# The last 64 rows of a down product stacked over 128 rows, a scan output product padded to 128 rows, and a multiplication on VectorE instead of GpSimd

## The edit

The last 64 columns of h, once coded, are rescaled twice into both halves of a 128-wide group (`twice`), so their transpose carries the same 64 rows in both halves. The same is done for the down weights, and of those the lower partitions keep the high part and the upper partitions are overwritten with the low part. One matmul over 128 rows then gives high by high plus high by low, and a second one takes the low part of h against the same operand. The scan's states stand in a buffer of 128 rows of which 112 are zero, and its output product runs over all 128. The multiplication of h by the reciprocal scale goes from GpSimd to VectorE. The lists of calls of all four engines are reordered.

```diff
-        cT, dskip = params[0:NS, cols["c_t"]], params[:, cols["d_skip"]]
+        cT, dskip = params[:, cols["c_t"]], params[:, cols["d_skip"]]
...
-        delta, dBx, dA, hs = (sb(n, [NS, T, P]) for n in ("delta", "dBx", "dA", "hs"))
+        delta, dBx, dA = (sb(n, [NS, T, P]) for n in ("delta", "dBx", "dA"))
+        hs = sb("hs", [P, T, P])
...
+            def twice(quantised, code, scale):
+                b0, b1 = FULL * P // BLK, FF // BLK
+                return nc.gpsimd.tensor_tensor(blocks(quantised[:, FF:FC * P]), blocks(code[:, FULL * P:FF].bitcast(BF16)),
+                                               per_block(scale[:, b0:b1], b1 - b0), ALU.mult)
...
-            def f_y(i):                    # GpSimd
-                pool.wait_ge(f_inv_done, scale_count(n, part))
-                nc.gpsimd.tensor_tensor(blocks(h[:, s, at]), blocks(h[:, s, at]), per_block(hinv[:, s, b0:b1], b1 - b0),
-                                        ALU.mult).then_inc(f_y_done, 1)
...
-                nc.gpsimd.tensor_tensor(blocks(hq[:, s, at]), blocks(hk[:, s, at].bitcast(BF16)),
-                                        per_block(hs1[:, s, b0:b1], b1 - b0), ALU.mult).then_inc(f_q_done, 1)
+                last = nc.gpsimd.tensor_tensor(blocks(hq[:, s, at]), blocks(hk[:, s, at].bitcast(BF16)),
+                                               per_block(hs1[:, s, b0:b1], b1 - b0), ALU.mult)
+                if part == 1:
+                    last = twice(hq[:, s], hk[:, s], hs1[:, s])
+                last.then_inc(f_q_done, 1)
...
-            nc.gpsimd.memset(hq[:, :, FF:FC * P], 0.0).then_inc(pad_set, 1)
-            for k in range(N_GU, N_W):
-                nc.gpsimd.memset(wst[k][:, FF:FC * P], 0.0).then_inc(pad_set, 1)
+            nc.gpsimd.memset(hs[:], 0.0).then_inc(hs_zeroed, 1)
...
             def w_lo(i):
                 whole, high, low = w_at(i)
                 dve.wait_ge(w_copied, i + 1)
+                if i >= 2 * N_GU and i % 2:
+
+                    n = FULL - HT_GROUPS[1][0]
+                    nc.vector.scalar_tensor_tensor(low[:, 0:n], whole[:, 0:n], UP_Q, high[:, 0:n].bitcast(F32), ALU.mult,
+                                                   ALU.subtract)
+                    low, whole, high = high[REST:P, n], whole[REST:P, n], high[REST:P, n]
                 nc.vector.scalar_tensor_tensor(low, whole, UP_Q, high.bitcast(F32), ALU.mult, ALU.subtract).then_inc(w_lo_done, 1)
...
+            def f_y(i):                    # VectorE
+                dve.wait_ge(f_inv_done, scale_count(n, part))
+                nc.vector.tensor_tensor(blocks(h[:, s, at]), blocks(h[:, s, at]), per_block(hinv[:, s, b0:b1], b1 - b0),
+                                        ALU.mult).then_inc(f_y_done, 1)
...
                 for c in range(*HT_GROUPS[j]):
-                    rows = P if c < FULL else REST
-                    for k, (left, right) in enumerate(((hT_hi, wd_hi), (hT_hi, wd_lo), (hT_lo, wd_hi))):
-                        last = nc.tensor.matmul(DN[:, 0:D], left[0:rows, n % DEPTH, c], right[0:rows, c], start=(c == 0 and k == 0),
-                                                stop=(c == FC - 1 and k == 2))
+                    terms = ((hT_hi, wd_hi), (hT_hi, wd_lo), (hT_lo, wd_hi)) if c < FULL else ((hT_hi, wd_hi), (hT_lo, wd_hi))
+                    for k, (left, right) in enumerate(terms):
+                        last = nc.tensor.matmul(DN[:, 0:D], left[:, n % DEPTH, c], right[:, c], start=(c == 0 and k == 0),
+                                                stop=(c == FULL and k == 1))
```

More of the change, by code:

```diff
@@ L313, in w_q @@
                 pool.wait_ge(w_scale_done, k + 1)
-                nc.gpsimd.tensor_tensor(blocks(wst[k][:, 0:n]), blocks(wk[k][:, 0:n].bitcast(BF16)),
-                                        per_block(wscale[:, k, 0:nb], nb), ALU.mult).then_inc(w_q_done, 1)
-            def f_y(i):
-                n, part = divmod(i, 2)
-                s, at = n % DEPTH, PARTS[part]
-                b0, b1 = at.start // BLK, at.stop // BLK
-                pool.wait_ge(f_inv_done, scale_count(n, part))
-                nc.gpsimd.tensor_tensor(blocks(h[:, s, at]), blocks(h[:, s, at]), per_block(hinv[:, s, b0:b1], b1 - b0),
-                                        ALU.mult).then_inc(f_y_done, 1)
+                last = nc.gpsimd.tensor_tensor(blocks(wst[k][:, 0:n]), blocks(wk[k][:, 0:n].bitcast(BF16)),
+                                               per_block(wscale[:, k, 0:nb], nb), ALU.mult)
+                if k >= N_GU:
+                    last = twice(wst[k], wk[k], wscale[:, k])
+                last.then_inc(w_q_done, 1)
             def a_sg():
@@ L402, in _ @@
             f_q(2)
[L403 removed]
             f_q(3)
[L405 removed]
             f_q(4)
+            f_q(5)
             s_veps(0)
[L408 removed]
             s_rstd(0)
[L410 to L412 removed]
+            s_skip(0)
             s_veps(1)
             s_rstd(1)
+            f_q(6)
+            s_skip_add(0)
             f_q(7)
[L416 removed]
             s_skip(1)
             s_veps(2)
[L419 removed]
             s_skip_add(1)
@@ L423, in _ @@
             x_rstd(4)
+            s_skip(2)
+            s_skip_add(2)
             s_veps(3)
             s_rstd(3)
-            s_skip(2)
             x_q(4)
-            s_skip_add(2)
+            s_skip(3)
             x_veps(5)
@@ L639, in _ @@
             a_sT(1)
+            w_code(0)
             a_eT(0)
             a_eT(1)
-            w_code(0)
+            a_stok(0)
             w_code(1)
             a_gi()
+            a_exp(0)
+            s_expA()
+            a_exp(1)
             w_code(2)
-            a_exp(0)
-            a_stok(0)
+            w_code(3)
             a_stok(1)
-            a_exp(1)
             a_probT(0)
[L651 to L655, removed]
             w_copy(0)
             w_copy(1)
+            a_exp(2)
+            a_exp(3)
+            a_probT(1)
+            w_copy(2)
+            w_copy(3)
             a_tanh(0)
             a_tanh(1)
+            w_copy(4)
             a_probT(2)
-            w_copy(2)
-            w_copy(3)
+            a_probT(3)
+            w_copy(5)
             x_norm(0)
-            a_probT(3)
             x_norm(1)
+            a_tanh(2)
             x_code(0)
-            w_copy(4)
-            a_tanh(2)
-            w_copy(5)
             w_copy(6)
             x_T(0)
+            a_tanh(3)
             x_code(1)
+            w_copy(7)
             w_code(4)
-            a_tanh(3)
+            f_silu(0)
             x_T(1)
             x_norm(2)
-            f_silu(0)
+            x_norm(3)
             f_silu(1)
-            x_norm(3)
+            f_silu(2)
             x_code(2)
-            f_silu(2)
+            x_code(3)
             f_silu(3)
             x_T(2)
-            x_code(3)
             f_silu(4)
             f_silu(5)
-            w_copy(7)
             f_code(0)
             f_code(1)
+            f_silu(6)
+            w_copy(8)
             x_T(3)
-            f_silu(6)
             f_silu(7)
             f_silu(8)
-            w_copy(8)
+            w_copy(9)
             f_code(2)
@@ L715, in _ @@
             s_zrelu(0)
+            s_exp(0)
             s_zrelu(1)
-            s_exp(0)
             s_log(0)
+            f_code(7)
             s_lnT(1)
@@ L725, in _ @@
             s_zrelu(2)
+            s_zrelu(3)
+            f_hT(7)
             s_exp(1)
-            s_zrelu(3)
             s_log(1)
@@ L730, in _ @@
             s_dA(1)
+            s_zrelu(4)
+            s_zrelu(5)
             x_code(4)
@@ L741, in _ @@
             s_zabs(7)
-            s_exp(3)
-            s_dA(2)
-            s_log(3)
             s_zrelu(6)
             s_zrelu(7)
+            s_dA(2)
+            s_exp(3)
+            s_log(3)
             x_code(5)
+            tables(TANH_SILU)
             f_silu(12)
@@ L754, in _ @@
             f_silu(15)
+            f_silu(16)
             x_T(6)
-            f_silu(16)
             f_code(8)
-            x_code(7)
             f_silu(17)
             f_silu(18)
+            f_code(9)
+            x_code(7)
             f_silu(19)
+            f_silu(20)
             x_T(7)
-            f_silu(20)
-            f_code(9)
+            f_hT(8)
             f_code(10)
             f_code(11)
-            f_hT(8)
             f_silu(21)
             f_silu(22)
+            f_code(12)
             f_hT(9)
+            f_hT(10)
             f_silu(23)
-            f_code(12)
             f_code(13)
-            f_hT(10)
+            f_code(14)
             f_hT(11)
-            f_code(14)
             f_hT(12)
@@ L983, in f_inv @@
                 nc.vector.reciprocal(hinv[:, s, at], hs1[:, s, at]).then_inc(f_inv_done, 1)
+            def f_y(i):
+                n, part = divmod(i, 2)
+                s, at = n % DEPTH, PARTS[part]
+                b0, b1 = at.start // BLK, at.stop // BLK
+                dve.wait_ge(f_inv_done, scale_count(n, part))
```

(250 more changed lines are left out.)

45 lines of the change are left out of this document (10 added, 35 removed).

## What the kernel has to compute

```python
def fp4_linear(x, w):                       # blocks of 16 along the last dim: scale, code, rescale
    return einsum('bsk,nk->bsn', fp4_quant_dequant(x), fp4_quant_dequant(w))
x = x + attn_a(layernorm(x))                # 8 x 512 x 256, softmax attention, tanh
x = x + ffn(layernorm(x))                   # h = silu(x Wg) * (x Wu), 704 wide; h Wd, all fp4_linear
x = x + attn_b(layernorm(x))                # 16-state scan over the 512 rows:
    # delta = softplus(x Wdelta + b).mean(-1); dA = exp(delta A); dBx = delta (x B)
    # h_t = dA_t h_(t-1) + dBx_t;  y = h C + D x
x = x + ffn(layernorm(x))
return x
```

## The kernel as it stood

| | before |
|---|---|
| median of 3 runs | 120.25 us (119.53 to 120.34) |
| the profiled execution's own time | 120.41 us |
| span of its slowest core | 118.6 us |
| TensorE busy | 109.7 us (92%) |
| VectorE busy | 93.0 us (78%) |
| ScalarE busy | 69.2 us (58%) |
| GpSimd busy | 59.4 us (50%) |

### Profiler output for the unedited kernel

The page is one execution under the profiler, slowest core; times in us unless marked ns, Lnnn a source line. Parts: engine busy times, 40 slices in busy tenths (PEclk is TensorE's granted clock), DMA queues, the critical chain, the costliest instruction groups (busy, mean ns, idle before and its releaser), DMA issues. The chain is left out here.

```text
span 118.6 us, 1979 instructions; the slowest of 8 cores (116.4 to 118.6 us)
## 1 busy us (share of the span) xinstructions
PE 109.7 (92%) x592; PEld 85.9 (72%) x592; DVE 93.0 (78%) x279; ACT 69.2 (58%) x159; POOL 59.4 (50%) x94
## 2 busy tenths in 40 slices
PE   4998799999999699999999999979998999999990
PEld 2357586548987488888988988657675779899980
DVE  0535897998999999999997588864889899887521
ACT  4025527979788855578656845383876655654410
POOL 4230000899642382667747687390270648988100
PEclk9999999999999999999999999985999999999999
DMA  3999940000000000000000000000000000001111
GB/s 103 188 309 320 292 142 0 0 6 0 0 3 3 0 0 0 0 6 0 3 0 0 6 0 3 0 0 0 0 0 0 6 0 3 0 0 47 44 47 47
DMA packets 2315, 4.67 MB, mean 39 GB/s; under 512 B 256, under 2 KB 768, under 8 KB 2304
## 3 DMA queue, kind: packets, MB, share of 16 engines
q1 hardware_dynamic: 2304, 4.54, 13.2%
HBM read 4.02 MB, written 0.52 MB: 38 GB/s over the span
## 5 line engine op out<-in xcount | busy, mean ns | idle before, releaser
L1441 PE MATMUL gu_ps<-wgu_hi,xT_hi 128*128 128x512 f32 (+1 forms) x48 | 15.9, 412 | 1.2 <-DVE xT_lo L941 1.2
L314 POOL TENSOR_TENSOR wst<-wk,wscale 128x1024 f32<-128x1024 bf16 (+2 forms) x5 | 8.8, 1757 | 14.1 <-DVE wk L813 14.1
L348 POOL TENSOR_TENSOR hq<-hk,hs 128x512 f32<-128x512 bf16 (+1 forms) x16 | 12.6, 789 | 5.8 <-DVE hk L813 5.6
L1473 PE MATMUL dn_ps<-wd_hi,hT_hi 128*128 128x256 f32 (+1 forms) x48 | 15.0, 313 | 0.4 <-DVE X L993 0.4
L1441 PE MATMUL gu_ps<-wgu_lo,xT_hi 128*128 128x512 f32 (+1 forms) x48 | 14.1, 376 | 0.0
L322 POOL TENSOR_TENSOR h<-h,hinv 128x512 f32<-128x512 f32 (+1 forms) x16 | 12.5, 792 | 3.3 <-DVE hinv L983 3.3
L1441 PE MATMUL gu_ps<-wgu_hi,xT_lo 128*128 128x512 f32 (+1 forms) x48 | 14.1, 375 | 0.0
L337 POOL TENSOR_TENSOR xq<-xk,xs 128x256 f32<-128x256 bf16 x8 | 5.0, 621 | 17.1 <-DVE xk L813 15.6
L1473 PE MATMUL dn_ps<-wd_lo,hT_hi 128*128 128x256 f32 (+1 forms) x48 | 13.4, 279 | 0.0
L1473 PE MATMUL dn_ps<-wd_hi,hT_lo 128*128 128x256 f32 (+1 forms) x48 | 13.4, 279 | 0.0
L570 ACT ACTIVATE silu<-gu_ps 128x256 f32<-128x256 f32 (+1 forms) x24 | 8.5, 362 | 5.2 <-PE gu_ps L1441 5.0
(11 more groups left out here) (124 smaller groups left out, 264.9 us busy)
## 6 DMA issues: line engine op xcount, KB each, us to landing
wst<-in_w_gate_up_dram SPq DMA_DIRECT2D x2, 512.0 KB, 8.2
wst<-in_w_down_dram SPq DMA_DIRECT2D x2, 352.0 KB, 10.4
X<-in_x_dram SPq DMA_DIRECT2D x2, 256.0 KB, 3.4
out_dram<-X SPq DMA_DIRECT2D x4, 128.0 KB, 2.2
wst<-in_w_gate_up_dram SPq DMA_DIRECT2D x1, 384.0 KB, 9.2
params<-in_small_dram SPq DMA_DIRECT2D x1, 275.0 KB, 5.9
wspT<-in_w_spin_t_dram SPq DMA_DIRECT2D x1, 256.0 KB, 5.4
wjT<-in_w_j_t_dram SPq DMA_DIRECT2D x1, 256.0 KB, 8.1
```

Of the source, the lines that this page charges most:

```text
L314: nc.gpsimd.tensor_tensor(blocks(wst[k][:, 0:n]), blocks(wk[k][:, 0:n].bitcast(BF16)), per_block(wscale[:, k, 0:nb], nb), ALU.mult).then_i ...
L348: nc.gpsimd.tensor_tensor(blocks(hq[:, s, at]), blocks(hk[:, s, at].bitcast(BF16)), per_block(hs1[:, s, b0:b1], b1 - b0), ALU.mult).then_i ...
L1441: last = nc.tensor.matmul(gu_ps[:, to], left[:, n % DEPTH, c], right[:, c, to], start=(k == 0 and c == 0), stop=(k == 2 and c == C - 1))
L1473: last = nc.tensor.matmul(DN[:, 0:D], left[0:rows, n % DEPTH, c], right[0:rows, c], start=(c == 0 and k == 0), stop=(c == FC - 1 and k == 2))
```

## Measured

The edit saved 1.1% of the run time.

The changed kernel is faster by 1.1%: the ratio to the kernel before is 0.989, 95% interval 0.986 to 0.992. On the 120.34 us median of the kernel before, that is about 119.0 us. Of 20 runs of the changed kernel, eight took 128.4 to 129.5 us, with two cores of one die at a granted clock near 0.83, and two more were a little over the rest; the ratio is over the ten fast ones.

The account below looks back on a forecast made before the run. TensorE, 92% busy, was taken to bound the kernel where the change acts. Measured 120.25 us less 3.1 and 0.6 plus 1.0 is 117.6, less 0.8 for closed gaps gives 116.8 us, range 114.9 to 119.2.

Parts of the forecast that it names:

- A down product loses 0.39 us on TensorE.: Last group of each down product: two full-row matmuls, three steps of about 0.36 us instead of 0.75 us, 0.39 us less per tile.
- 3.1 us over eight tiles, 1.6 of it in the last four: Down products: the per-tile TensorE saving adds to 3.1 us over eight tiles, 1.6 in the last four, where TensorE is the chain.
- The output products save 0.1 to 0.2 us each.: Scan's four output products, two passes of 16 rows each: they lose their shape switches, 0.1 to 0.2 us each, 0.6 together.
- The small duplicated block costs GpSimd some tenths a tile, off the path.: Second rescaling of h's last 64 columns: costs GpSimd some tenths of a us a tile, off the path.
- In the second feed-forward GpSimd is the fuller of the two, and VectorE has room.: Second feed-forward: VectorE has room for its added multiplications of h, about 0.9 us a tile, 7 us in all.
- Moving the multiplications costs 1 us of waits, the new order gives 0.8 us back.: VectorE's added work makes TensorE wait 1 us in the first feed-forward; earlier quantised h lets the new order close 0.8 us of gaps.

## Looking back

### Why the prediction was wrong

The forecast was 116.8 us, 114.9 to 119.2; measured were about 119.0 us, ratio 0.989 (0.986 to 0.992). The direction was right. The time stands at the upper end of the range, and the gain was 1.3 us where 3.5 us were forecast.

**The main cause** is that the time saved on TensorE arrived only in part, and that the work which makes the saving possible took 1.1 us of it back. With TensorE's part alone (two full-row matmuls in the last group of each down product, output product over 128 rows, nothing added for it on other engines but one clearing of a buffer) the kernel took 0.978 of the time before (0.973 to 0.984), 2.6 us off. With the duplicated block (GpSimd rescales the last 64 columns of h and of the down weights a second time) and the split low part of the down weights on VectorE added, it took 0.9875 (0.982 to 0.993), 1.5 us off. With the multiplication of h on VectorE and the new order on top, it is the changed kernel, 0.989.

**"A down product loses 0.39 us on TensorE."** Right in its mechanism, and in size for five of the eight: 0.75 us became 0.35 us. The 64-row shape cost 0.20 us going in, 0.23 us after its first matmul and 0.20 us going out, where a step on full rows takes 0.12 us. The Trainium skill's TensorEngine Tiling (Array Packing), section Key Properties, says that a change of tiling mode drains TensorE; the trace agrees, with these longer steps at each change of shape. Where the next matmul has another shape anyway, the step out stays: behind the third down product a matmul on 16 columns follows, and the group became 0.44 us. Over the eight the changed kernel saves 3.0 us on TensorE, 3.1 us were forecast.

**"3.1 us over eight tiles, 1.6 of it in the last four", all put on the path.** This step failed. It rested on TensorE being 92% busy, an average over the whole kernel. With TensorE's part alone the stretch from the first down product to the first output product, with three down products in it, got 0.56 us shorter, and these had saved 1.07 us (0.40, 0.36 and 0.31). In that stretch TensorE waits for a sum that VectorE adds late: the addition started 3.65 us after the first down product before and 3.64 us with TensorE's part alone, and TensorE's wait for it grew from 0.18 to 0.67 us. With both added and the old order of calls, putting 64-row matmuls back into the first feed-forward's four down products, 1.4 us of TensorE's work, cost 0.3 to 0.4 us. The tail from the second feed-forward's first down product got 1.16 us shorter with TensorE's part alone, not 1.6.

**"The output products save 0.1 to 0.2 us each."** Too low. The stretch from the second feed-forward's first gate-up product to its first down product holds two of them and no down product, and with TensorE's part alone it got 0.60 us shorter: 0.3 us each on the net, a wait of 0.3 us for the second scan result that fell away included. In the scan stretch ahead of it, which holds a down product too, 0.23 us show.

**"The small duplicated block costs GpSimd some tenths a tile, off the path."** Wrong in its second half. It takes 0.30 us a tile, and the transposes wait for it: behind the second feed-forward's third down product TensorE stands 0.37 us for the block, and 0.12 us where the block isn't made. That accounts for nearly all of the 0.27 us by which the tail is longer. Together with the split low part of the down weights it cost 1.1 us by the times and 1.4 us by the distances between TensorE's milestones in the traces. The two weren't tried apart; 0.5 us fall between the first down product and the first output product, where no low part of the weights is made, so there the block is the likely cause.

**"In the second feed-forward GpSimd is the fuller of the two, and VectorE has room."** The first half is a misreading, and the room was small. From 81 to 113 us of the kernel before, VectorE is busy for 25.9 us and GpSimd for 17.0 us (core 1). The multiplications cost VectorE 1.04 us a tile, not 0.9, 8.3 us in all and not 7, and in the changed kernel it is busy for 28.4 us of those 32.

**"Moving the multiplications costs 1 us of waits, the new order gives 0.8 us back."** The net of 0.2 us was right (0.9890 against 0.9875), but by luck, as neither term was. The move alone, in the old order and right behind each reciprocal, cost 7 us (125.74 against 118.78 us). The new order with the multiplications on GpSimd took 128.68 us, about 10 us more than the changed kernel, but more than half of that comes from one place of its list, where GpSimd stands 3.2 us for reciprocals while the first tile's codes are ready, and from a clock of 0.50 for 3.4 to 6.8 us behind it. So what VectorE's added work and the new order are worth each is open. Inside the pair, against the old order with the multiplications on GpSimd, the early stretch got 1.0 us longer, that up to the first output product 1.4 us shorter, and that up to the second feed-forward's first down product 0.8 us longer. The early loss is not waste: with the old lists up to the first gate-up product the kernel took 119.86 us, about 1 us slower than the changed one, for the following stretch grew from 17.31 to 18.95 us.

### What to carry to other kernels

Price a saving on the busiest engine stage by stage: here it counted in full only where that engine waited for nobody, and a run with that engine's part alone, everything else left out, shows in one measurement how much can arrive. Look at what follows a shape that you remove: where the next product has another shape itself, the switch stays. Count the work that a smarter operand layout puts on the other engines as on the path when a transpose or a product waits for its result, however small it is. When a change moves work between engines and reorders them too, a run with one half alone also tests the place that the moved calls got in the list: here either half alone was 4 to 8% slower than the kernel before, the one with the new order in good part through one ill-placed pair of calls, and both together gained nothing over the state without both.

### What the hardware showed that was not expected

A 192-wide shift of 16-bit codes on VectorE usually takes 0.20 us, but took 1.01 us when it began 0.12 us behind a rescaling on GpSimd, and it ended with it: GpSimd's ran from 59.76 to 60.82 us, VectorE's from 59.88 to 60.89 us. The instructions on the tile of codes, in the kernel before (core 1) and after (core 1), ns min/median/max:

```profile
L813 DVE TENSOR_SCALAR hk<-hk x16: 199/284/1075, 52.0 to 109.6; 128x512 uint16<-128x512 uint16 x8, 128x192 uint16<-128x192 uint16 x8
```

```profile
L800 DVE TENSOR_SCALAR hk<-hk x16: 201/220/494, 51.4 to 109.3; 128x512 uint16<-128x512 uint16 x8, 128x192 uint16<-128x192 uint16 x8
```

With 10.7 us less work on GpSimd the longest fell from 1.08 to 0.49 us. The Trainium skill's SBUF — State Buffer, section Who interferes with whom, says that VectorE in its two-port modes and GpSimd take a shared pair of ports as an exclusive lock, and that whoever comes second blocks until the first has ended; the trace agrees, as the shift ended 0.07 us after the rescaling. That this shift runs in such a mode is not in the trace. Whatever stands behind such an instruction in VectorE's list is late by as much, here the addition that TensorE's next down product needed.
